# An LSTM cell from a product of pairs and a plain sum, its tanh in PSUM, and one bank for the output gate

## The diff under test

Three things change in the step of all three chains. The gates i, f and g get one tanh of 48 columns, which waits for the third matmul of the last group of four; it writes them beside the cell, so that one scalar_tensor_tensor makes (i+1)*g and (f+1)*cell, and a tensor_tensor over 16 columns adds the two in place of the scan over 32. Gate o has a tanh of its own. The tanh of the cell is written into a PSUM bank in place of SBUF, and the two products that make the hidden state read it there. The PSUM banks are dealt out anew: gates i, f and g have two banks for each chain, in chunks of 8 steps, filled after steps 1, 3 and 5; gate o has one bank for each chain, and its next chunk is filled after the chunk's last step, once the tanh of o has read it.

```diff
+STEPS = 8
+CHUNKS = T // STEPS
+SLOT_GATE = (I_, F_, G_, O_)
...
+def ifg_bank(m, k):
+    return m.bank[k][:, 0:STEPS * 3 * B].rearrange("p (t g b) -> p t g b", t=STEPS, g=3)
+def o_bank(m, k):
+    return m.bank[k][:, 0:STEPS * B].rearrange("p (t b) -> p t b", t=STEPS)
...
-    def __init__(self, sb, sem, d, name):
+    def __init__(self, sb, sem, d, name, cell_bank):
         self.d = d
-        self.tanh_fi = sb(f"tanh_fi_{name}", [P, 2, B], F32)
-        self.planes = sb(f"planes_{name}", [P, 3, B, 2], F32)
-        self.scanned = sb(f"scanned_{name}", [P, B, 2], F32)
-        self.cell_one = sb(f"cell_one_{name}", [P, 2, B], F32)
-        self.out_gate, self.tanh_cell, self.h = (
-            sb(f"{part}_{name}", [P, B], F32) for part in ("out_gate", "tanh_cell", "h"))
-        (self.s_z_fi, self.s_z_go, self.s_t_fi, self.s_t_go, self.s_terms, self.s_out_gate, self.s_scan,
+        self.tanh_cell = cell_bank[:, 0:B]
+        self.ifg_cell = sb(f"ifg_cell_{name}", [P, 4, B], F32)
+        self.terms = sb(f"terms_{name}", [P, 2, B], F32)
+        self.twice_cell, self.tanh_o, self.out_gate, self.h = (
+            sb(f"{part}_{name}", [P, B], F32) for part in ("twice_cell", "tanh_o", "out_gate", "h"))
+        (self.s_z_ifg, self.s_z_o, self.s_t_ifg, self.s_t_o, self.s_terms, self.s_out_gate, self.s_twice,
          self.s_cell, self.s_tanh_cell, self.s_hi, self.s_h, self.s_lo) = (sem(f"{s}_{name}") for s in (
-             "z_fi", "z_go", "t_fi", "t_go", "terms", "out_gate", "scan", "cell", "tanh_cell", "hi", "h", "lo"))
+             "z_ifg", "z_o", "t_ifg", "t_o", "terms", "out_gate", "twice", "cell", "tanh_cell", "hi", "h", "lo"))
     def start(self, nc, own):
-        own.link(nc.vector.memset(self.planes[:], 0.0))
-        own.link(nc.vector.memset(self.scanned[:], 0.0))
-        own.link(nc.vector.memset(self.cell_one[:, 1, :], 1.0))
-        nc.vector.memset(self.cell_one[:, 0, :], 0.0).then_inc(self.s_cell, 1)
-def pe_gates(nc, pe, m, c, n, h_hi, h_lo, fi, go):
-    z = (fi[:, 0, :], fi[:, 1, :], go[:, 0, :], go[:, 1, :])
+        own.link(nc.vector.memset(self.twice_cell[:], 0.0))
+        nc.vector.memset(self.ifg_cell[:, 3, :], 0.0).then_inc(self.s_cell, 1)
+def pe_gates(nc, pe, m, c, n, h_hi, h_lo, ifg, o):
+    z = (ifg[:, 0, :], ifg[:, 1, :], ifg[:, 2, :], o)
     pe.wait_ge(c.s_hi, n + 1)
     for w in (m.u_lo[c.d], m.u_hi[c.d]):
-        for g in range(4):
-            nc.tensor.matmul(z[g], w[:, g, :], h_hi, start=False, stop=False, skip_group_check=True)
+        for k, g in enumerate(SLOT_GATE):
+            nc.tensor.matmul(z[k], w[:, g, :], h_hi, start=False, stop=False, skip_group_check=True)
     pe.wait_ge(c.s_lo, n + 1)
-    for g in range(4):
-        last = nc.tensor.matmul(z[g], m.u_hi[c.d][:, g, :], h_lo, start=False, stop=True, skip_group_check=True)
-        if g == I_:
-            last.then_inc(c.s_z_fi, 1)
-    last.then_inc(c.s_z_go, 1)
-def act_gates(nc, act, c, n, fi, go):
-    act.wait_ge(c.s_z_fi, n + 1)
-    nc.scalar.activation(c.tanh_fi[:], fi, ACT.Tanh, scale=1.0 / Z_SCALE).then_inc(c.s_t_fi, 1)
-    act.wait_ge(c.s_z_go, n + 1)
-    nc.scalar.activation(c.planes[:, 0:3:2, :, 0], go, ACT.Tanh, scale=1.0 / Z_SCALE).then_inc(c.s_t_go, 1)
+    for k, g in enumerate(SLOT_GATE):
+        last = nc.tensor.matmul(z[k], m.u_hi[c.d][:, g, :], h_lo, start=False, stop=True, skip_group_check=True)
+        if g == G_:
+            last.then_inc(c.s_z_ifg, 1)
+    last.then_inc(c.s_z_o, 1)
+def act_gates(nc, act, c, n, ifg, o):
+    act.wait_ge(c.s_z_ifg, n + 1)
+    nc.scalar.activation(c.ifg_cell[:, 0:3, :], ifg, ACT.Tanh, scale=1.0 / Z_SCALE).then_inc(c.s_t_ifg, 1)
+    act.wait_ge(c.s_z_o, n + 1)
+    nc.scalar.activation(c.tanh_o[:], o, ACT.Tanh, scale=1.0 / Z_SCALE).then_inc(c.s_t_o, 1)
 def act_cell(nc, act, c, n):
-    act.wait_ge(c.s_scan, n + 1)
-    nc.scalar.activation(c.tanh_cell[:], c.scanned[:, :, 1], ACT.Tanh, scale=0.5).then_inc(c.s_tanh_cell, 1)
+    act.wait_ge(c.s_twice, n + 1)
+    nc.scalar.activation(c.tanh_cell, c.twice_cell[:], ACT.Tanh, scale=0.5).then_inc(c.s_tanh_cell, 1)
 def dve_terms(nc, dve, c, n):
-    dve.wait_ge(c.s_t_fi, n + 1)
+    dve.wait_ge(c.s_t_ifg, n + 1)
     dve.wait_ge(c.s_cell, n + 1)
-    nc.vector.scalar_tensor_tensor(c.planes[:, 0:2, :, 1], c.tanh_fi[:], 1.0, c.cell_one[:], ALU.add, ALU.mult
+    nc.vector.scalar_tensor_tensor(c.terms[:], c.ifg_cell[:, 0:2, :], 1.0, c.ifg_cell[:, 2:4, :], ALU.add, ALU.mult
                                    ).then_inc(c.s_terms, 1)
-def dve_scan(nc, dve, c, n):
+def dve_sum(nc, dve, c, n):
     dve.wait_ge(c.s_terms, n + 1)
-    dve.wait_ge(c.s_t_go, n + 1)
-    pairs = lambda z: z.rearrange("p b two -> p (b two)")
-    nc.vector.tensor_tensor_scan(pairs(c.scanned[:]), pairs(c.planes[:, 1]), pairs(c.planes[:, 0]), 0.0,
-                                 ALU.mult, ALU.add).then_inc(c.s_scan, 1)
-def dve_rest(nc, dve, c, scans):
-    nc.vector.tensor_scalar(c.out_gate[:], c.planes[:, 2, :, 0], 1.0, 0.5 * X_SCALE, ALU.add, ALU.mult
+    nc.vector.tensor_tensor(c.twice_cell[:], c.terms[:, 0, :], c.terms[:, 1, :], ALU.add).then_inc(c.s_twice, 1)
+def dve_rest(nc, dve, c, n, sums):
+    dve.wait_ge(c.s_t_o, n + 1)
+    nc.vector.tensor_scalar(c.out_gate[:], c.tanh_o[:], 1.0, 0.5 * X_SCALE, ALU.add, ALU.mult
                             ).then_inc(c.s_out_gate, 1)
-    dve.wait_ge(c.s_scan, scans)
-    nc.vector.tensor_scalar(c.cell_one[:, 0, :], c.scanned[:, :, 1], 0.5, None, ALU.mult).then_inc(c.s_cell, 1)
+    dve.wait_ge(c.s_twice, sums)
+    nc.vector.tensor_scalar(c.ifg_cell[:, 3, :], c.twice_cell[:], 0.5, None, ALU.mult).then_inc(c.s_cell, 1)
 def dve_hidden(nc, dve, c, n, h_hi):
     tt = nc.vector.tensor_tensor
-    tt(h_hi, c.out_gate[:], c.tanh_cell[:], ALU.mult).then_inc(c.s_hi, 1)
-    tt(c.h[:], c.out_gate[:], c.tanh_cell[:], ALU.mult).then_inc(c.s_h, 1)
+    tt(h_hi, c.out_gate[:], c.tanh_cell, ALU.mult).then_inc(c.s_hi, 1)
+    tt(c.h[:], c.out_gate[:], c.tanh_cell, ALU.mult).then_inc(c.s_h, 1)
...
-        banks = [[[m.bank[4 * d + 2 * p + j][:].rearrange("p (g t b) -> p g t b", g=2, t=CH) for j in range(2)]
-                  for p in range(2)] for d in range(2)]
+        banks = [[ifg_bank(m, 2 * d + p) for p in range(2)] for d in range(2)]
+        o_banks = [o_bank(m, 4 + d) for d in range(2)]
         def at(d, step):
-            p, s = divmod(step, CH)
-            s = CH - 1 - s if d else s
-            return [z[:, :, s, :] for z in banks[d][p]]
+            q, s = divmod(step, STEPS)
+            s = STEPS - 1 - s if d else s
+            return banks[d][q % 2][:, s], o_banks[d][:, s]
...
+                def fill(d, q, k):
+                    g = SLOT_GATE[k]
+                    z = banks[d][q % 2][:, :, k, :] if k < 3 else o_banks[d]
+                    first = COLS + STEPS * B * (CHUNKS - 1 - q if d else q)
+                    nc.tensor.matmul(z, m.w_hi[d][:, g, :], m.xs[:, bass.ds(first, STEPS * B)],
+                                     start=(k in (0, 3)), stop=False, skip_group_check=True)
+                    nc.tensor.matmul(z, m.w_lo[d][:, g, :], m.xs[:, bass.ds(first, STEPS * B)],
                                      start=False, stop=False, skip_group_check=True)
                     nc.tensor.matmul(z, m.lstm_bias[d][:, GATE_FROM[g], :], m.ones3[:],
                                      start=False, stop=False, skip_group_check=True)
                 for d in range(2):
-                    for unit in range(8):
-                        fill(d, 0, unit, COLS + (NCH - 1) * COLS * d + (unit % 2) * HALFCH)
-                for i in range(NCH // 2):
-                    for step in range(2 * CH):
-                        p, s = divmod(step, CH)
-                        for d in range(2):
-                            fi, go = at(d, step)
-                            pe_gates(nc, pe, m, ch[d], 2 * CH * i + step, h[d][0][:], h[d][1][:], fi, go)
-                            if s % 2 == d:
-                                unit = s // 2
-                                col = (unit % 2) * HALFCH + (COLS * (NCH - 1 - p) - 2 * COLS * i if d else
-                                                            COLS * (2 + p) + 2 * COLS * i)
-                                fill(d, 1 - p, unit, col)
+                    for k in range(4):
+                        fill(d, 0, k)
+                for step in range(T):
+                    q, s = divmod(step, STEPS)
+                    for d in range(2):
+                        pe_gates(nc, pe, m, ch[d], step, h[d][0][:], h[d][1][:], *at(d, step))
+                        if s in (1, 3, 5) and q + 1 < CHUNKS:
+                            fill(d, q + 1, s // 2)
+                        if d == 1 and s == STEPS - 1 and q + 1 < CHUNKS:
+                            pe.wait_ge(ch[0].s_t_o, step + 1)
+                            fill(0, q + 1, 3)
+                        if d == 0 and s == 0 and q > 0:
```

(75 more changed lines are left out.)

## What the kernel has to compute

```python
def _lstm(xWb, U, reverse=False, return_sequences=False):
    def step(carry, xw):
        h, c = carry
        z = xw + h @ U
        i, f, g, o = jnp.split(z, 4, axis=-1)
        i = jax.nn.sigmoid(i)
        f = jax.nn.sigmoid(f)
        g = jnp.tanh(g)
        o = jax.nn.sigmoid(o)
        c = f * c + i * g
        h = o * jnp.tanh(c)
        return ((h, c), h)
    (hT, _), hs = jax.lax.scan(step, (h0, c0), xs, reverse=reverse)
...
h_fwd = _lstm(x @ Wf + bf, Uf, reverse=False)
h_bwd = _lstm(x @ Wb + bb, Ub, reverse=True)
latent = jnp.concatenate([h_fwd, h_bwd], axis=-1)
rep = jnp.broadcast_to(latent[:, None, :], (x.shape[0], x.shape[1], 2 * H))
dec = _lstm(rep @ Wd + bd, Ud, return_sequences=True)
return dec @ Wo + bo
...
h = _L0_tok_ref(x, ...)
h = h + _L0_attn_ref(_layernorm(h, axis=-1), ...)
h = h + _L0_ffn_ref(_layernorm(h, axis=-1), ...)
```

## The kernel as it stood

| what | before |
|---|---|
| median of 3 executions (lowest to highest) | 4297.12 us (4296.41 to 4299.64) |
| the profiled execution's own time; its span in the profile | 4298.29 us; 4296.5 us |
| busy share of the span: PE, PEld, DVE, ACT | 78%, 48%, 78%, 41% |
| encoder: first to last store of a hidden state, 2048 half-steps | 494.2 to 2384.2 us |
| decoder: first to last store of a hidden state, 1024 steps | 2391.2 to 4259.5 us |
| 650 to 2400 us: busy PE, DVE, ACT; granted clock | 1398.13, 1580.70, 785.46 us; 0.50 |
| 2600 to 4200 us: busy PE, DVE, ACT; granted clock | 1242.96, 1102.49, 625.53 us; 0.69 |
| VectorE on 128x256 f32, one operand in PSUM (`sums`); all in SBUF (`centred`) | 424 ns; 419 ns |

### Profiler output for the unedited kernel

How to read it: one execution, slowest core, us unless ns; L and a number is a source line. 1 busy time by engine, 2 the same in 40 slices (tenths; PEclk the granted TensorE clock), 3 DMA queues, 4 the chain that set the end, 5 groups by cost and what they waited for, 6 DMA issues and landing times. The chain is left out here.

```text
span 4296.5 us, 136120 instructions
## 1 busy us (share of the span) xinstructions
PE 3358.3 (78%) x46409; PEld 2057.4 (48%) x46409; DVE 3339.2 (78%) x23280; ACT 1759.9 (41%) x9834; POOL 86.3 (2%) x131
## 2 busy tenths in 40 slices
PE   6888788888788888888887587777778777777777
PEld 2232366666566666666666344444444444444443
DVE  5767799999999999999999666676666766666675
ACT  3333344444444444444444333333333333333333
POOL 7000000000000000000000000000000000000000
PEclk8888755555555555555555577666776666777667
DMA  3000000000000000000000000000000000000000
GB/s 83 15 20 20 9 3 3 3 3 3 3 3 3 3 3 3 3 3 3 3 3 3 4 5 5 6 6 7 6 5 5 6 7 6 7 5 7 5 7 6
DMA packets 49505, 32.47 MB, mean 8 GB/s; under 512 B 37661, under 2 KB 46877, under 8 KB 48806
## 3 DMA queue, kind: packets, MB, share of 16 engines
q1 hardware_dynamic: 48806, 23.77, 2.1%
HBM read 15.37 MB, written 8.39 MB: 6 GB/s over the span
## 5 line engine op out<-in xcount | busy, mean ns | idle before, releaser
L727 PE MATMUL bank<-enc_hi,u_lo 128*128 128x16 f16 x8192 | 563.4, 179 | 366.8 <-DVE enc_hi L775 363.5
L727 PEld LDWEIGHTS bank<-enc_hi,u_lo 128*128 128x128 f16 x8192 | 377.4, 107 | 729.0 <-DVE enc_hi L775 729.0
L727 PE MATMUL bank<-ring_hi,u_lo 128*128 128x16 f16 x4096 | 275.1, 177 | 443.3 <-DVE ring_hi L775 431.4
L727 PEld LDWEIGHTS bank<-ring_hi,u_lo 128*128 128x128 f16 x4096 | 181.4, 103 | 903.9 <-DVE ring_hi L775 879.3
L730 PE MATMUL bank<-enc_lo,u_hi 128*128 128x16 f16 x8192 | 563.7, 179 | 6.4 <-DVE enc_lo L781 0.2
L752 DVE SCALAR_TENSOR_TENSOR planes_dec<-tanh_fi_dec,cell_one_dec 128x32 f32<-128x32 f32 x1024 | 198.3, 194 | 420.8 <-ACT tanh_fi_dec L738 410.4
L727 PE MATMUL bank<-enc_hi,u_hi 128*128 128x16 f16 x8192 | 520.2, 174 | 0.0
L738 ACT ACTIVATE tanh_fi_dec<-bank 128x32 f32<-128x32 f32 x1024 | 202.5, 198 | 711.9 <-PE bank L730 711.9
L745 ACT ACTIVATE tanh_cell_fwd<-scanned_fwd 128x16 f32<-128x16 f32 x1024 | 222.2, 217 | 519.7 <-DVE scanned_fwd L760 519.7
L745 ACT ACTIVATE tanh_cell_bwd<-scanned_bwd 128x16 f32<-128x16 f32 x1025 | 222.4, 217 | 515.2 <-DVE scanned_bwd L760 515.2
L745 ACT ACTIVATE tanh_cell_dec<-scanned_dec 128x16 f32<-128x16 f32 x1024 | 221.8, 217 | 440.2 <-DVE scanned_dec L760 440.2
(11 more groups left out here) (273 smaller groups left out, 8046.8 us busy)
## 6 DMA issues: line engine op xcount, KB each, us to landing
g_rows<-tok_d_gamma_batched_dram SPq DMA_DIRECT2D x8, 512.0 KB, 6.6
x_rows<-in_x_dram SPq DMA_DIRECT2D x16, 256.0 KB, 3.0
kept_h<-tok_ln_h SPq DMA_DIRECT2D x32, 128.0 KB, 2.1
res<-kept_h SPq DMA_DIRECT2D x32, 128.0 KB
out_dram<-sums SPq DMA_DIRECT2D x32, 128.0 KB
raw_wd<-in_L_attn_Wd_dram SPq DMA_DIRECT2D x2, 256.0 KB
raw_experts<-in_L_ffn_W_dram SPq DMA_DIRECT2D x2, 256.0 KB
raw_u<-in_L_attn_Uf_dram SPq DMA_DIRECT2D x1, 256.0 KB
```

The source lines that it names most:

```text
L727: nc.tensor.matmul(z[g], w[:, g, :], h_hi, start=False, stop=False, skip_group_check=True)
```

## Expected

The LSTM steps were taken to be bound by latency, not by any engine's busy time. Savings of 61 us in the encoder and 31 in the decoder gave 4297 - 92 = 4205 us, range 4130 to 4270.

## On the chip

Run time went down by 2.6%.

The changed kernel takes 4185.25 us, median of 4 executions (4184.72 to 4186.61), against 4296.76 us for the kernel before: a ratio of 0.9742, 95% interval 0.9725 to 0.9759. That is 112 us less. By the stores of the hidden states, the encoder went from 1890.0 to 1793.9 us (96 less), the decoder from 1868.3 to 1852.5 us (16 less).

A forecast was written before the change was run, and what follows sets the result against it.

The forecast's parts named there:

- The sign: Whole kernel: the change makes it faster, chance 0.86; within 0.2% 0.05, slower 0.09.
- the tanh in PSUM: Cell's tanh written to PSUM, in encoder and decoder: estimated to save 0.02 us.
- A second loop: Encoder: hidden state over last matmuls and gates' tanh to products; lengthened by the change, at 0.88 us it now binds.
- the first loop: Encoder: VectorE's fixed order through products, scan, cell's tanh and hidden state; falls from 0.91 to 0.84 us.
- The encoder's term: Encoder: 0.03 us less in each of 2048 half-steps, 61 us in all.
- the additional matmul: Gates' tanh waits for one more matmul, claimed to cost 0.03 us.
- The decoder's term: Decoder: 0.05 + 0.02 - 0.04 is 0.03 us less a step, 31 us in 1024 steps.
- the longer way to the products: Decoder: products wait for the gates' tanh, later by 0.03 us for a matmul and 0.01 for 16 more columns.
- the fills: Fills of the PSUM banks: claimed to keep their number and fit the gaps; no time in the sum.
- The way to the other side: VectorE's read of PSUM costs the sum's saving: encoder stays 0.91, decoder pays about 0.05 us a step, 4348 us; slower 0.09.
- The single bank for gate o: Gate o's PSUM bank: no term of its own; the prediction only said that the fills fit the gaps.

## Review

### Why the time fell by 2.6%, and where the prediction's terms were off

The prediction said 4205 us (4130 to 4270), and the kernel took 4185.25 us in place of 4296.76. The sign and the mechanism in the encoder were right and the time lay in the range; two terms of the sum were off, in opposite ways: the encoder's by 35 us, the decoder's by 15. That the sum came within 20 us is partly luck.

**The main cause.** The encoder's half-step was set by a loop through VectorE's fixed order: hidden state of one direction, products of the other, scan, tanh of the cell, hidden state. The change takes 0.05 us out of it between sum and tanh (sum 175 ns, scan 225) and 0.03 between the tanh and the hidden state (tanh into PSUM 187 ns, into SBUF 217). The half-step fell from 0.906 to 0.867 us, and the encoder from 1890.0 to 1793.9 us: 96 of the 112 us. With the sum turned back into a scan and the tanh put back into SBUF, all else as changed, the half-step was 0.906 again, the encoder took 1876.4 us and the kernel 4347.4 us, 1.1% more than before the change. So the sum and the tanh in PSUM make the shorter half-step and 82 of the encoder's 96 us. The regrouping of the gates with its new chunks makes the other 14, though not by a shorter half-step; in the decoder it costs (a quiet step of 1.793 us in place of 1.751), and for the whole kernel it is a loss by itself.

**A second loop binds now: right.** The prediction let the first loop fall to 0.84 and a second one, over the matmuls and the gates' tanh, bind at 0.88. It binds at 0.867: products to the low half of the hidden state 0.11, to its matmuls 0.23, to the gates' tanh 0.28, to the products 0.25. That is why the two savings replace each other: from the kernel with neither (encoder 1876.4 us), the sum alone takes 74 us off the encoder, the tanh in PSUM alone 58, both together 82. That ScalarE's order of the two tanhs binds instead was tried by the kernel with the scan put back: the encoder took 25 us more, where that theory wanted 105.

**The encoder's term was too small: 61 us forecast, 96 measured.** Two things were missed. The half-step over the second loop was put at 0.88 and is 0.867. The forecast read 0.27 us from the low half's first matmul to the gates' tanh in one half-step, and added 0.03 for the additional matmul. By the median of all 2048 half-steps this distance went from 0.259 to 0.288: the 0.03 was right, and what it was added to was 0.01 too long. The forecast also held the products at 0.18 us behind the other direction's hidden state, while they slid to 0.21 in the median; but the low half is made behind them, its matmuls moved from 0.53 to 0.55 after the hidden state, and the two nearly cancel. So the half-step fell by 0.039 and not 0.03, 80 us in 2048. The other 16 us lie outside the typical half-step. Before the change the encoder takes 1890.0 us where 2048 half-steps of 0.906 make 1855.5, 34 us over; after, 1793.9 where 2048 of 0.867 make 1775.6, 18 over. By the stores, 12 of these 16 us are in odd long half-steps: before, 128 of them add 31 us; after, 96 add 18. Another 2 us are in the very first half-step. In a long half-step one VectorE operation, always one of the same few, starts up to 0.3 us late. Where the trace names no cause it says "issue" (32 such stops before and 48 after, 8.3 us in both), as in the timeline of the kernel before:

```profile
610.89 0.23 DVE L760 TENSOR_TENSOR_SCAN scanned_fwd<-planes_fwd 128x32 f32<-128x32 f32 x1 [0.27 <-issue]
```

With scan and tanh both put back there were 96 long half-steps again, and the encoder was 21 us over (1876.4 less 2048 x 0.906), so most of these 16 us belong to the regrouping or the new chunks. Why such stops became rarer or shorter was not tried.

**The decoder's term was too large: 31 us forecast, 16 measured, by two errors against each other.** The step itself gained more than forecast, 0.05 us in place of 0.03 (1.751 to 1.700): sum and tanh saved 0.08 where 0.07 was put down, the way from the hidden state to its low half became 0.01 shorter, which was not in the sum, and the longer way to the products cost 0.04 as forecast. But the forecast multiplied by all 1024 steps: of TensorE's other work it weighed the fills alone, and put the experts' matmuls at nothing. With the experts' large matmuls left out of both kernels the decoders differ by 49.9 us, at a clock of 0.50 in both; with them by 15.8. So about 34 us of the decoder's gain are given back in the experts' steps.

The stores and the granted clock show where. The decoder goes in rounds of 32 steps, with the experts' work at fixed steps of a round. Four steps of each round are as long after as before, at the same clock in both kernels; all of them together took 282.6 us before and 282.1 after, so they miss a gain of 6 us. The four steps of each round around the rise of TensorE's clock from 1.2 to 2.4 GHz took 235.5 us before and 262.2 after, 27 us more. Before, the clock rises in the first of the four in 26 of 31 rounds; after, in the third in 30 of 31. All other steps gained 42 us. That the clock makes these steps long is seen within the kernel before, in which it rose late in a few rounds. The same three steps of two rounds that follow each other (length, busy us of each engine and instructions, then the granted clock):

```profile
2899.65:2906.43 6.78, 6.78 (x51) 2.32 (x49) 3.19 (x21) 2.63 (x11) 0.00 (x0) 0.50 0.00 1
2959.92:2965.12 5.20, 4.56 (x51) 2.10 (x50) 3.18 (x22) 2.63 (x11) 0.00 (x0) 1.00 0.00 0
```

So over the decoder the granted clock fell from 0.69 to 0.65, and the mean f32 matmul of the experts went from 704 to 751 ns. A third kernel agrees: with the tanh in SBUF the quiet step is 0.04 longer, yet the decoder takes only 2 us more, at a clock of 0.69 and 709 ns a matmul. Why the clock rises two steps later was not tried.

**The tanh in PSUM: right, and a little more than forecast.** ScalarE's tanh of 16 columns takes 187 ns into PSUM and 217 into SBUF, 0.03 where 0.02 was estimated. The size was luck: the estimate came from a tanh that reads PSUM, and what was changed is where the tanh writes. The Trainium skill ("ScalarE: Activation LUTs", section "Step-by-step: what each stage is for") calls PSUM the destination of lower latency; this trace agrees, with 187 against 217 ns.

**The way to the other side did not come.** It was that VectorE pays for reading the tanh from PSUM. It does not: its product takes 172 ns with the tanh in PSUM, 176 with it in SBUF. The Trainium skill ("Perfetto Trace Analysis", section "Optimizing Scalar/DVE Operations") gives VectorE an access overhead of about 125 ns on PSUM against about 60 ns on SBUF; this trace does not agree for an operation with one of its two operands in PSUM, and the measurement decides.

**The single bank for gate o: rightly left out of the sum.** With two banks, and no wait for the last read, the kernel took 4197.01 us, against 4196.98 with one bank, both with the tanh in SBUF.

### What to carry to other kernels

In a recurrence, write down every loop of waits through a step, not the binding one alone: what a saving is worth is the distance to the next loop, and two savings on the same loop replace each other. Count a saving per step only over the steps that the chain sets; where other work fills the gaps and sometimes overruns them, leave that work out of both kernels once, to see what the chain gained and what it gave back. Here a shorter step also moved TensorE's granted clock (0.69 to 0.65 over the decoder): compare the clock over a stretch before two kernels' durations there are compared.

### What the runs showed of the hardware

The granted clock of TensorE depended on the length of a step in no simple way. With the same experts' work, the clock over the decoder was 0.65 at a quiet step of 1.700 us, 0.69 at 1.740 and 1.751, and 0.64 at 1.793; in the last case 0.04 us more per step than before cost 70 us, not 41, in an execution 9 us above that kernel's median. Most steps hardly felt the clock: before the change the median step took 1.753 us at 0.50 and 1.738 at 1.00. The steps with the experts' matmuls did, as the 6.78 and 5.20 us above show. Here the changed kernel's stretch, from the windows of the trace, and that of the kernel with scan and tanh in SBUF:

```profile
2293.00:4146.00 1853.00, 1459.70 (x16557) 766.99 (x16558) 1218.54 (x8282) 702.68 (x3472) 0.00 (x0) 0.65 0.02 6
```

```profile
2379.00:4317.00 1938.00, 1494.88 (x16555) 776.13 (x16556) 1284.70 (x8276) 717.97 (x3470) 0.00 (x0) 0.64 0.02 6
```

A tanh of 16 columns that writes PSUM took 187 ns and one that writes SBUF 217, and VectorE's read of it cost nothing (172 ns from PSUM, 176 from SBUF).
